# The router's normalisation and top-2 choice, batched on VectorE at the head of the expert stage

## The diff under test

The exponentials and their sums of all 32 sequences are kept in two tiles (`e_logits`, expert by expert with the sequence innermost, and `e_sums`). DVE's normalisation, max, max_index and the two copies leave the attention step. At the head of the expert stage, before block 0, DVE now normalises all sequences at once, takes the first choice by a maximum over experts and a search for the lowest expert that has it, and lowers its score by 2; the second choice is taken after block 0, where the one-hot tiles were made from `gate_experts` before. TensorE's count of the choices waits for 14 counted DVE operations instead of 3. The other hunks pass the two new tiles through the functions and drop semaphores that are no longer used.

```diff
--- before.py
+++ after.py
@@ -877,9 +871,8 @@
                     act.activation(maxT[:, :], bank[2][:, 0:T], ACT.Copy).then_inc(max_copied, 1)
                 if back2.yes:
                     act.wait_ge(neg_logit_done, back2.next)
-                    after(act, gate_done, back2.i)
-                    act.activation(e_logit[:, :], bank[1][:, 0:EXPERTS], ACT.Exp, bias=neg_logit[:, 0:1],
-                                   accum_out=e_sum[:, 0:1]).then_inc(e_done, 1)
+                    act.activation(e_logits[:, :, back2.i], bank[1][:, 0:EXPERTS], ACT.Exp, bias=neg_logit[:, 0:1],
+                                   accum_out=e_sums[:, bass.ds(back2.i, 1)]).then_inc(e_done, 1)
                 if back1.yes:
                     act.wait_ge(aq_turned, back1.next)
                     act.activation(aqT[:, :, :], turned_words, ACT.Copy, bias=-LOW_HALF).then_inc(aqT_done, 1)
@@ -999,6 +992,7 @@
                     dve.tensor_tensor(max_parts[:, :, 2, :], max_parts[:, :, 1, :], upper[:, :, 1, :], ALU.subtract).then_inc(max_split, 1)
                 if back3.yes:
                     dve.wait_ge(logits_done, back3.next)
+                    after(dve, e_done, back3.i)
                     dve.tensor_reduce(neg_logit[:, :], bank[1][:, 0:EXPERTS], X_AXIS, ALU.max, negate=True).then_inc(neg_logit_done, 1)
                 if ahead2.yes and ahead2.i not in (1, 2):
                     row_stats(ahead2)
@@ -1041,18 +1035,6 @@
                     after(dve, rstd2_done, back2.i * RSTD)
                     dve.wait_ge(stats2_done, back2.next)
                     dve.bn_aggr(moments2[:, :], stats2[:, :]).then_inc(moments2_done, 1)
-                if back3.yes:
-                    dve.wait_ge(e_done, back3.next)
-                    dve.reciprocal(e_inv[:, :], e_sum[:, :]).then_inc(e_inv_done, 1)
-                    dve.wait_ge(e_inv_done, back3.next)
-                    dve.tensor_scalar(gate[:, :], e_logit[:, :], e_inv[:, 0:1], None, ALU.mult).then_inc(gate_done, 1)
-                    dve.wait_ge(gate_done, back3.next)
-                    dve.max(top_v[:, :], gate[:, :]).then_inc(top_v_done, 1)
-                    dve.wait_ge(top_v_done, back3.next)
-                    dve.max_index(top_i[:, :], top_v[:, :], gate[:, :]).then_inc(top_i_done, 1)
-                    dve.tensor_scalar(row(gate_values, back3.i), top_v[:, 0:TOP], 1.0, None, ALU.mult).then_inc(gates_kept, 1)
-                    dve.wait_ge(top_i_done, back3.next)
-                    dve.tensor_scalar(row(gate_experts, back3.i), top_i[:, 0:TOP], 1.0, None, ALU.mult).then_inc(gates_kept, 1)
                 if back2.yes and back2.i == SEQS - 1:
                     first_rows_lo(1)
                 if now.yes:
@@ -1066,7 +1048,7 @@
                     dve.tensor_reduce(max_parts[:, 0, 0, :], S[:, 0, :].rearrange("p (m t) -> p m t", m=PER_GROUP), X_AXIS, ALU.max, negate=True).then_inc(max_done, 1)
 
             unrolled(body)
-            dve.wait_ge(gates_kept, 2 * SEQS)
+            dve.wait_ge(e_done, SEQS)
 
         @block.tensor
         def _(pe):
@@ -1357,6 +1339,7 @@
             return ctx.enter_context(nc.semaphore(name))
 
         SETS = TOP * SEQS
+        CHOICE_STEPS = 2 + TOP * 5 + 2
 
         MARKED = 8
         MARK_BLOCKS = SETS // MARKED
@@ -1382,6 +1365,7 @@
         y = sb("y_rows", [P, 2, D])
         comb = [sb(f"comb{i}", [P, TOP, D]) for i in range(2)]
         slot_i = sb("slot_i", [P, TOP * SEQS], I32)
+        gate_values = sb("gate_values", [P, SEQS, TOP])
         lane = sb("lane", [P, 1])
         row_no = sb("row_no", [P, P])
         seq_no = sb("seq_no", [P, SETS])
@@ -1416,6 +1400,8 @@
         tile_i = early(y, 768, 1, TOP * SEQS, I32)
         row_f = early(y, 832, 1, TOP * SEQS)
         table_lo = early(y, 896, 1, SLOT_TILES)
+        scores, is_top, rank = e_logits, before, in_seq
+        e_inv, first_rank = upto[:, 0, :], upto[:, 1, :]
         below = sb("below", [P, P])
 
         S = first.S
@@ -1752,11 +1738,29 @@
 
 
 
+            def over_experts(v):
+                return v.unsqueeze(1).to_broadcast([P, E, SEQS])
+
+            def plan_scores():
+                did(dve.reciprocal(e_inv, e_sums[:, :]))
+                did(dve.tensor_tensor(scores[:, :, :], scores[:, :, :], over_experts(e_inv), ALU.mult))
+
+            def take_top(t):
+
+                did(dve.tensor_reduce(gate_values[:, :, t], scores[:, :, :].rearrange("p e s -> p s e"), X_AXIS, ALU.max))
+                did(dve.tensor_tensor(is_top, scores[:, :, :], over_experts(gate_values[:, :, t]), ALU.is_equal))
+                did(dve.scalar_tensor_tensor(out=rank, in0=expert_no, scalar=float(E), in1=is_top, op0=ALU.subtract, op1=ALU.mult))
+                did(dve.tensor_reduce(first_rank, rank.rearrange("p e s -> p s e"), X_AXIS, ALU.min))
+                did(dve.tensor_tensor(hot[t], rank, over_experts(first_rank), ALU.is_equal))
+
+            def plan_first():
+                plan_scores()
+                dve.wait_ge(made, 6)
+                take_top(0)
+                did(dve.scalar_tensor_tensor(out=scores[:, :, :], in0=hot[0], scalar=-2.0, in1=scores[:, :, :], op0=ALU.mult, op1=ALU.add))
+
             def plan_choices():
-                dve.wait_ge(made, 6)
-                for t in range(TOP):
-                    choice = gate_experts[:, :, t].unsqueeze(1).to_broadcast([P, E, SEQS])
-                    did(dve.tensor_tensor(hot[t], expert_no, choice, ALU.is_equal))
+                take_top(1)
                 did(dve.tensor_tensor(chosen, hot[0], hot[1], ALU.add))
 
             def plan_blocks():
@@ -1947,6 +1951,7 @@
                         combine(SEQS - 2, 0, xr[0])
                         combine(SEQS - 1, 1, xr[1])
 
+            plan_first()
             each_block(dve, body, plan_choices, plan_blocks, plan_experts, plan_slots, mark_slots, None, read_table)
             dve.wait_ge(combined, SEQS * TOP)
             take_y(N - 1, "C")
@@ -1955,7 +1960,7 @@
         def _(pe):
             def count_choices():
                 pe.wait_ge(masked, 2)
-                pe.wait_ge(counted, 3)
+                pe.wait_ge(counted, CHOICE_STEPS)
                 flat = chosen.rearrange("p e s -> p (e s)")
                 pe.matmul(route_ps[:, 0:SE], below[:, :], flat, start=True, stop=True)
                 pe.matmul(route_ps[:, SE:2 * SE], ones[:, :], flat, start=True, stop=True).then_inc(masked, 1)
...
```

More of the change, by code:

```diff
@@ L608, in __init__, with attend @@
         self.next = self.i + 1
-def attend(nc, first, y, z2, table, packed, w_stage, router_t, x2_dram, x2T_dram, H, rows_i, h_in, wT, w_scale, S_bc, ident, ones, gate_values, gate_experts):
+def attend(nc, first, y, z2, table, packed, w_stage, router_t, x2_dram, x2T_dram, H, rows_i, h_in, wT, w_scale, S_bc, ident, ones, e_logits, e_sums):
     with ExitStack() as ctx:
@@ L677, in attend @@
         neg_logit = sb("neg_logit", [P, 1])
[L678 to L683, removed]
         S = first.S
@@ L710, in attend @@
                  " o_scaled z2_done aq_turned aqT_done projected residual_done stats2_done moments2_done rstd2_done x2_done x2_turned x2T_done"
-                 " parts_done parts_copied logits_done neg_logit_done e_done e_inv_done gate_done top_v_done top_i_done gates_kept").split()
+                 " parts_done parts_copied logits_done neg_logit_done e_done").split()
         s = {n: sem(n) for n in names}
@@ L718, in attend @@
          o_scaled, z2_done, aq_turned, aqT_done, projected, residual_done, stats2_done, moments2_done, rstd2_done, x2_done, x2_turned, x2T_done,
-         parts_done, parts_copied, logits_done, neg_logit_done, e_done, e_inv_done, gate_done, top_v_done, top_i_done, gates_kept) = s.values()
+         parts_done, parts_copied, logits_done, neg_logit_done, e_done) = s.values()
         CONSTS = 4
@@ L1339, with experts @@
 SLOT_TILES = 2 * FULL_BLOCKS + HALF_BLOCKS
-def experts(nc, first, packed, w_stage, x2_dram, x2T_dram, y_dram, out, H, ident, ones, gate_values, gate_experts):
+def experts(nc, first, packed, w_stage, x2_dram, x2T_dram, y_dram, out, H, ident, ones, e_logits, e_sums):
     with ExitStack() as ctx:
@@ L2062, in tower @@
         ident, ones = sb("ident", [P, P]), sb("ones", [P, P])
-        gate_values, gate_experts = sb("gate_values", [P, SEQS, TOP]), sb("gate_experts", [P, SEQS, TOP])
+        e_logits, e_sums = sb("e_logits", [P, EXPERTS, SEQS]), sb("e_sums", [P, SEQS])
         w_stage = sb("w_stage", [P, PACKED])
@@ L2079, in tower @@
                   [a["w_q_t"], a["w_k_t"], a["w_v_t"], a["w_o_t"]], H, rows_i, h_in, wT, w_scale, S_bc, ident, ones)
-            attend(nc, first, y, z2, a["table"], a["packed"], w_stage, a["router_t"], x2_dram, x2T_dram, H, rows_i, h_in, wT, w_scale, S_bc, ident, ones, gate_values, gate_experts)
-        experts(nc, first, a["packed"], w_stage, x2_dram, x2T_dram, y_dram, out, H, ident, ones, gate_values, gate_experts)
```

(2 more changed lines are left out.)

## The computation

```python
h = embedding_with_lora(x)                       # 32 x 128 x 512
h = h + attention(layernorm(h))                  # 16 heads, quantised activations and ternary weights
x = layernorm(h)
logits = jnp.einsum('bsd,ed->bse', x, Wr)        # 8 experts
scores = jax.nn.softmax(logits, axis=-1)
topk_scores, topk_idx = jax.lax.top_k(scores, 2)
w_full = jnp.sum(jax.nn.one_hot(topk_idx, 8) * topk_scores[..., None], axis=-2)
routed = sum over e of w_full[e] * (silu(x @ Wg[e].T) * (x @ Wu[e].T)) @ Wd[e].T
shared = (silu(x @ Wsg.T) * (x @ Wsu.T)) @ Wsd.T
h = h + routed + shared
```

## Where the time went without the edit

| | |
|---|---|
| times of three executions | 1479.66, 1486.5 and 1893.55 us |
| span of the profiled execution | 1480.5 us |
| TensorE (PE) busy over the span | 1382.4 us, 93% |
| VectorE (DVE) busy | 1119.5 us, 76% |
| ScalarE (ACT) busy | 871.1 us, 59% |
| GpSimd (POOL) busy | 396.4 us, 27% |
| attention stage, 431 to 442 us: PE, DVE, ACT, POOL busy of 11 us | 10.66, 10.02, 8.60, 4.89 us |
| one attention step: from one e_logit (480.02) to the next (491.10) | about 11.09 us |
| e_logit of the first and of the last sequence | 247.2 and 590.0 us |
| first routing operation of DVE in the expert stage (L1759) | 599.6 us |
| granted TensorE clock, mean | 0.987 of full speed |

### Profiler output for the unedited kernel

How to read it: one execution, slowest core, us unless ns; L and a number is a source line. 1 busy time by engine, 2 the same in 40 slices (tenths; PEclk the granted TensorE clock), 3 DMA queues, 4 the chain that set the end, 5 groups by cost and what they waited for, 6 DMA issues and landing times.

```text
span 1480.5 us, 37357 instructions
## 1 busy us (share of the span) xinstructions
PE 1382.4 (93%) x14187; PEld 1130.0 (76%) x14250; DVE 1119.5 (76%) x2214; ACT 871.1 (59%) x1501; POOL 396.4 (27%) x470
## 2 busy tenths in 40 slices
PE   6587879999999998999999999999999999999997
PEld 1121237777777776999999999988989889999997
DVE  3377768999999985786557777878778777677776
ACT  4688847777778875433235666666566665433331
POOL 6500054444444431022111211111111110133333
PEclk9899999999999999999999999999999999999999
DMA  9999962223223211221115778777777776444365
GB/s 341 386 374 367 412 178 59 67 72 78 64 71 78 57 59 72 81 94 43 43 44 196 269 244 271 248 258 246 264 270 237 257 252 240 155 139 135 128 230 195
DMA packets 77905, 269.41 MB, mean 182 GB/s; under 512 B 9696, under 2 KB 10336, under 8 KB 71392
## 3 DMA queue, kind: packets, MB, share of 16 engines
q1 hardware_dynamic: 61360, 223.88, 41.8%
q0 software_dynamic: 16432, 44.05, 11.3%
HBM read 224.12 MB, written 43.78 MB: 181 GB/s over the span
## 4 chain that ended last, share of the span: by engine, by line
PE 27%; DVE 12%; issue 10%; ACT 8%; DMA 3%; another core or an unknown queue 0%; DVEq 0%; ACTq 0%; SPq 0%
PE up_ps L554 4%; PE up_ps L556 4%; PE up_ps L555 4%; DVE w_split L1740 4%; ACT w_split L1658 4%; DMA w_stage<-packed 3%; PE down_ps L555 3%; PE down_ps L556 3%; PE down_ps L554 3%; DVE h L1882 2%; ACT h_hi L1681 1%; DVE w_split L1741 1%; PE S L555 1%; PE S L554 1%; PE S L556 1%
## 5 line engine op out<-in xcount | busy, mean ns | idle before, releaser
L554 PE MATMUL up_ps<-xT_hi,w_split 128*128 128x256 f32 x1008 | 289.4, 287 | 10.5 <-DVE h L1901 8.6
L556 PE MATMUL up_ps<-xT_hi,w_split 128*128 128x256 f32 x1008 | 285.8, 284 | 0.0
L555 PE MATMUL up_ps<-xT_lo,w_split 128*128 128x256 f32 x1008 | 285.7, 283 | 0.0
L1681 ACT ACTIVATE h_hi<-h 128x256 fp32r<-128x256 f32 (+1 forms) x192 | 80.2, 418 | 267.3 <-DVE h L1882 206.3
L554 PEld LDWEIGHTS up_ps<-xT_hi,w_split 128*128 128x128 f32 x1008 | 193.4, 192 | 14.3 <-issue 11.8
L555 PEld LDWEIGHTS up_ps<-xT_lo,w_split 128*128 128x128 f32 x1008 | 193.6, 192 | 1.2
L556 PEld LDWEIGHTS up_ps<-xT_hi,w_split 128*128 128x128 f32 x1008 | 193.6, 192 | 0.0
L1626 POOL DMA_INDIRECT xr<-x_rows,slot_tokens x71 | 76.7, 1081 | 420.4 <-PE S L2045 376.0
L1658 ACT ACTIVATE w_split<-w_stage 128x1408 fp32r<-128x1408 f32 (+1 forms) x120 | 165.6, 1411 | 21.4 <-DMA w_stage<-packed 19.7
L554 PE MATMUL down_ps<-w_split,h_hi 128*128 128x512 f32 (+1 forms) x405 | 159.7, 394 | 4.3 <-DVE H L1860 4.3
L556 PE MATMUL down_ps<-w_split,h_lo 128*128 128x512 f32 (+1 forms) x405 | 160.8, 397 | 0.0
(11 more groups left out here) (322 smaller groups left out, 3371.9 us busy)
## 6 DMA issues: line engine op xcount, KB each, us to landing
W<-table SPq DMA_DIRECT2D x48, 1280.0 KB, 9.5
w_stage<-packed SPq DMA_DIRECT2D x80, 704.0 KB
w_stage<-packed SPq DMA_DIRECT2D x40, 768.0 KB, 4.4
slot_rows<-y_rows SPq DMA_DIRECT2D x32, 512.0 KB
xr<-x_turned SPq DMA_DIRECT2D x31, 512.0 KB
x_rows<-x SPq DMA_DIRECT2D x32, 256.0 KB, 2.1
x_turned<-x2T SPq DMA_DIRECT2D x32, 256.0 KB, 3.8
out<-H SPq DMA_DIRECT2D x32, 256.0 KB
```

The lines of the kernel that those rows point to most:

```text
L554: pe.matmul(out, a_hi, b_hi, start=first, stop=False)
L555: pe.matmul(out, a_hi, b_lo, start=False, stop=False)
L556: return pe.matmul(out, a_lo, b_hi, start=False, stop=last)
L1681: act.activation(h_hi[odd][0:f, j, :], h[0:f, j, :], ACT.Copy).then_inc(h_hi_done, 1)
```

## A guess before measuring

The prediction took TensorE, busy 10.66 of 11 us, to bound the attention step, so nothing comes back there. The before average of 1483.1 us plus 4.0 at the expert stage's head gave 1487 us, range 1478 to 1495.

## On the chip

Run time stayed within half a per cent, up by 0.41%.

| | before | after |
|---|---|---|
| median of 19 executions each | 1482.46 us | 1488.25 us |
| ratio to before, 95% interval | | 1.0041 (1.003 to 1.0052) |
| span of the profiled execution | 1480.5 us | 1483.8 us |
| DVE busy over the span | 1119.5 us | 1096.6 us |
| first to last exponentials of the router (32 sequences) | 247.2 to 590.0: 342.8 us | 246.4 to 589.0: 342.6 us |

The account below looks back on a forecast made before the run.

Parts of the forecast that it names:

- Almost nothing comes back from attention: Attention loop: six DVE operations, 1.08 us a step, leave; DVE just waits 1.3 us instead of 0.27; gain 0 to 3 us.
- The rival of 35 us back: Attention loop: DVE sets the step after all, 35 us back less 4, 1452 us; faster by over 2% had chance 0.05.
- The delay at the head: Head of the expert stage, DVE: first gating 2.6 us later, second choice adds 1.35 us, 4.0 us in all.
- The term mis-sized: Head of the expert stage, DVE: a 128x256 operation takes 0.44 us, about 0.45 with its wait.
- the starting value, 1483.1: Whole kernel: the two lower times of before average 1483.1 us, to which the forecast adds 4.0.
- TensorE's wait: Expert planning: TensorE already waits 0.9 us once for DVE's gating, so DVE's delay reaches it nearly whole.
- The prediction's way to end clearly slower: Expert stage: strided reductions take twice 0.45 us, waits lower TensorE's clock, some 30 us more, 1517 us; slower had chance 0.03.

## Review

### Why the prediction was right, and which of its terms were too small

**The cause of the measured 5.8 us.** Batching the router's choice put more work on DVE ahead of and between the first blocks of the expert stage, where DVE has no pause up to block 4 in which it could catch up, and TensorE has to wait for it. DVE's chain became 4.87 us longer (13.17 instead of 8.30 us from TensorE's first product of the stage to the operation behind the choices), and both DVE's first slot marks, the end of the routing plan, and the slot table that TensorE makes from them came 4.9 us later. Each half alone shows it: with only the operations of the attention steps taken out, and fixed experts standing in for the router's choice, the ratio to the kernel before is 0.9994 (0.9979 to 1.001); with them put back beside the batched choice it is 1.0028 (1.0004 to 1.0053), which holds the 1.0041 of the change.

**"Almost nothing comes back from attention" held.** The prediction read that the maximum over the attention scores, DVE's next operation behind the removed ones, waited 0.27 us for TensorE's score products, and not for them. After the change it waits 1.26 us, starts as long after those products as before, and the stage takes 342.6 us instead of 342.8. DVE was busy 10.02 of 11 us there, so by its share it looked like a bound; but the removed 1.08 us a step stood directly ahead of a wait for TensorE that followed anyway. The rival of 35 us back is out by far.

**The delay at the head had the right mechanism and was sized too small.** The prediction gave 2.6 us before the first gating and 1.35 us for the second choice, 4.0 us; it was 3.14 and 1.73, together 4.87. The term mis-sized is the maximum and minimum over experts: each was put at 0.45 us with its wait and took 0.60 to 0.63 us by itself, 0.64 to 0.67 from its start to the next operation's. The four of them make 0.80 of the 0.87 us that were missing. The time came out closer, 1488.25 us for 1487, by some luck: the starting value, 1483.1, was 0.6 us above the 1482.46 measured. The kernel before already had the same form, 32 results from 256 elements with 8 reads 32 elements apart, and its length was there to be read. These are rows of the kernel before:

```profile
623.30 0.48 DVE L1790 TENSOR_REDUCE y_rows<-y_rows 128x39 f32<-128x312 f32 x1
```

```profile
637.48 0.62 DVE L1823 TENSOR_REDUCE y_rows<-comb 128x32 f32<-128x256 f32 x1
```

The first reads 312 elements side by side in 0.48 us, the second 256 elements that lie 128 bytes apart in 0.62 us. The Trainium skill, "SBUF — State Buffer", section "Door 1: The DMA port swizzle", says that consecutive accesses that cross into a new 16-byte line pay a penalty; these two rows agree with it, though no run here changed the layout alone. If so, it is the price of keeping the sequence innermost in `e_logits`.

**TensorE's wait was foreseen; the lower clock behind it cost nothing.** The prediction took a wait of TensorE of 0.9 us for DVE's gating, while the routing is planned between the first blocks, as a sign that DVE has hardly a pause there, so that its delay goes through. It did: TensorE now waits 2.87 us in block 1 and 1.11 us at block 4. The first wait also lowered the granted clock (0.61 and 0.82 of full speed in the two stretches of 3 us behind it), which cost TensorE 1.8 us up to its counts of the choices. The prediction's way to end clearly slower had this lower clock worth 30 us, a figure that no row stood behind, and the reductions at twice 0.45 us, where they took some 1.4 times (its 1517 us leaves out the 1.8 us that twice would add). The clock was worth nothing here, since without it TensorE would only have waited longer for DVE at block 4. Filling the wait with 22 extra matmuls kept the clock at 1.00 there and brought TensorE to the counts 1.5 us earlier; its wait at block 4 grew from 1.11 to 2.66 us, DVE's first slot marks stayed where they were (52.72 us instead of 52.69), and the ratio to the kernel before was 1.004 (1.0024 to 1.0056). In that trace the longer wait brought the lower clock behind block 4, where no wait follows up to the slot table, and the table came 1.6 us later than in the changed kernel. Here the time lost is not the sum of the waits and the slow clock of every stretch, but what the last wait before a stretch without slack lets through.

**An earlier first gating did not help.** With all of the choice moved behind block 0, so that the first gating came as early as before, the kernel took 1492.4 us, ratio 1.0054 (1.0035 to 1.0073): two operations and the wait for the constants, which had run in DVE's idle time at the head, joined the chain: DVE's first slot marks came 5.73 us later than before, where the change alone makes them 4.89 later. TensorE then waited 1.60 us for the choice and 2.48 us at block 4, with the lower clock behind both.

**What stays open.** The profiled executions show 4.3 us from the first product of the stage to the end (892.1 instead of 887.8), and 4.9 up to the slot table. About 0.6 us came back at TensorE's last wait, for DVE's additions near the end: counted from its first product of the stage TensorE reached it 6.0 us later than before and was released 4.4 us later. These are the two waits, before and after:

```profile
PE down_ps L554 <- DVE H L1860: 4.3, 1, 4.3
```

```profile
PE down_ps L554 <- DVE H L1864: 2.7, 1, 2.7
```

The median says 5.8, its interval 4.4 to 7.7. Whether the rest is scatter or something small of the change was not settled. Scatter of this size is there: the first exponentials came between 246.1 and 248.4 us in the six traces, and with the attention operations alone taken out TensorE reached that last wait 1.9 us later than before, and was released at the same time.

### What to carry to other kernels

Before moving small operations off a busy engine, look at the row behind them: if it already waits for another engine, even by 0.27 us, taking them out only makes that wait longer. Before putting work somewhere else, look at whether the other engines wait for this one there; here 35 us of scattered work cost nothing, and the batched work that took its place made TensorE's slot table 5 us later. And price a reduction by a row of the same access pattern, not by an elementwise row of the same size.

### What was not expected of the hardware

- A wait of TensorE of 2.87 us was followed by a granted clock of 0.61 and then 0.82 in stretches of 3 us, and the wait of 2.66 us at block 4 by 0.74 and 0.83 in stretches of 4 us; with the waits of 0.87 us (before) and 1.11 us (after) at the same place the clock was 1.00. The Trainium skill, "TensorE: Matmul & The Clock Gate", section "What's actually happening", says that the lower clock is the default state and that activity releases it; with 22 extra matmuls in the place of the wait the clock did stay at 1.00, so the trace agrees.
- The length of the wait alone does not tell whether the clock falls. Later in the expert stage TensorE waits 2.08 us (until 1032.54) in the kernel before and 2.09 us (until 1036.74) in the changed one, at the same point of the work; the clock around the end of the wait and behind it was 1.00 before and 0.72 after:

```profile
1032.00:1038.00 6.00, 5.46 (x46) 5.49 (x47) 4.76 (x10) 4.21 (x5) 1.64 (x2) 1.00 0.93 270
```

```profile
1036.00:1042.00 6.00, 5.26 (x32) 5.29 (x33) 4.32 (x8) 2.64 (x3) 1.84 (x2) 0.72 0.89 258
```

- The same lower clock cost nothing behind block 1 and 1.3 to 1.6 us behind block 4, by whether TensorE still had another engine to wait for ahead of the slot table.
- A reduction over 256 elements, the 8 of a result 128 bytes apart, took 0.60 to 0.63 us, one over 312 neighbouring elements 0.48 us.
